# A GRU over 64 steps: sums of weights and of x made in another order, reloads one by one, and a last step with x taken in early

## The chip, the cores and the metric

One core of a Trainium2 chip. The metric is the device time of one execution in microseconds; of several runs the median counts.

## The reference

```python
def cell(h, x):
    gi = x @ W_ih + b_ih
    gh = h @ W_hh + b_hh
    i_r, i_z, i_n = jnp.split(gi, 3, axis=-1)
    h_r, h_z, h_n = jnp.split(gh, 3, axis=-1)
    r = jax.nn.sigmoid(i_r + h_r)
    z = jax.nn.sigmoid(i_z + h_z)
    n = jnp.tanh(i_n + r * h_n)
    h_new = (1.0 - z) * n + z * h
    return (h_new, h_new)
xs = jnp.swapaxes(inputs, 0, 1)
_, hs = jax.lax.scan(cell, initial_state, xs)
...
x = x + _L0_cond_ref(cond_2048, x, L0_cond_W_ih, L0_cond_W_hh, L0_cond_b_ih, L0_cond_b_hh)
```

x is 128 x 64 x 512 (batch, steps, width), the initial state 128 x 512, both weights 512 x 1536, all float32.

## The kernel before, in words

Batch is on the 128 partitions. Every operand of a matmul is split into a high part (rounded by ScalarE to the type that PE multiplies) and a low part (what is left, subtracted by VectorE or GpSimd), and a product is three matmuls: high x high, high x low, low x high. Each has 512 columns.

A step has a part for the state and a part for x. The state's part is 36 matmuls, in the order reset gate, new gate, update gate (`state_step`), into the banks ps_r, ps_hn, ps_z. It starts when the low part of the transposed state, hT_lo, is there. From one state to the next runs this chain: reset gate (ScalarE, L570), times the new gate's sum and plus ps_in (VectorE, `reset_and_new`, L841 and L843), tanh (ScalarE, L574), `old_less_new` (VectorE, L853), `state_and_blocks` (VectorE: times the update gate L858, the state L860, transpose L807, nine block moves L815; ScalarE makes seven more), `round_state` on ScalarE, `split_state` (VectorE, L821: hT_lo in two halves), and the output `out_both` (VectorE, L871).

The part for x covers two steps at once, a pair. From pair 2 on (steps 4 and 5) it isn't done block by block but with 21 products of sums of x blocks (slots of l_hi and l_lo, up to `SUM_20`) and of sums of weight blocks ("factors", `FACTOR`, numbered 1 to 21). Steps 0 to 3 use plain blocks. The pauses of PE in the state's chain are filled with x's products: `first_window` and `second_window` of a pair, with `open_next`, `begin_next` and `share_next` for the next one.

The factors are made on the chip while steps 0 to 3 run. VectorE sums raw weight blocks in `raw` (`factor`, L905, and some part sums, L928, L931, L961, L962, L976), ScalarE rounds each (`round_piece`, L501), VectorE makes the low part (`low_piece`, L803). Sums overwrite raw blocks in place (`HOME`), so blocks have to be loaded again: four loads a second time, six a third time (`third_time`, SP, L262), these in one burst in step 1's place on SP's queue, behind the low parts of all nine factors of the list `EARLY`:

```python
                if u == 1:
                    for n in EARLY:
                        sp.wait_ge(w_lo_ready[PF[n]], 1)
                    for at in third_time:
                        load_again(at)
```

The nine factors of the list `LATE` follow in steps 2 and 3, and their last part (`rest_of_factors`: two sums and five low parts) in VectorE's step 4. GpSimd makes the sums of x for every pair (`sums_of_first_group`, `sums_of_other_groups`), their low parts (`low_left`), the low parts of the first four steps' x (`low_x`), and one bias sum (L769).

Nothing schedules the work: every engine runs its instructions in the order in which its function writes them, and waits on semaphores. SP's queue carries all loads and stores but the first x, which ScalarE's queue loads. At the start PE runs 13 warm-up matmuls on zeros, then `first_reset_products`, the first 12 matmuls, each waiting for the high or low part that it uses. The last step (`last_step`) updates the state in halves: times the update gate (L997), the state (L1000), plus x (L1003), each half stored as it is done.

Of the kernel before, what the change touches and what calls it, by code (L numbers as in the profile page):

```python
# [5 lines left out]
P = 128  # L6
UNROLL = 4
B = 32
VECTOR_MOVES = 9
WARM_UP = 13  # L10
GATE_R, GATE_Z, GATE_N = range(3)
# [23 lines left out]
def build(nc, x_t, x_last, cond, cond_t, w_ih, w_hh, b_ih, b_hh, out_t):  # L35
# [16 lines left out]
    with ExitStack() as ctx:  # L52
# [59 lines left out]
        def blocks(of, first, count=2):  # L112
# [14 lines left out]
                16: (GATE_R, 2), 1: (GATE_Z, 0), 3: (GATE_Z, 1),  # L127
# [13 lines left out]
        second_time = ((GATE_R, 0), (GATE_R, HC), (GATE_Z, 0), (GATE_Z, HC))  # L141
        third_time = ((GATE_Z, 0), (GATE_R, 0), (GATE_Z, HC), (GATE_R, HC), (GATE_N, 0), (GATE_N, 3))
        loaded_again = {at: sem(f"loaded_again{at[0]}{at[1]}") for at in third_time}
# [22 lines left out]

        x0_hi_ready = sem("x0_hi_ready")
# [45 lines left out]
        h_less_n_ready = sem("h_less_n_ready")  # L213
        z_part_ready = sem("z_part_ready")
# [29 lines left out]
        def _(sp):  # L244
# [14 lines left out]
            def load_again(at):  # L259
                g, c = at  # L260
                count = 1 if c % HC else HC
                sp.dma_start(blocks(raw, RAW[at], count), rows((w_ih, c, c + count, g))).then_inc(loaded_again[at], 16)  # L262
# [28 lines left out]
            for u in range(UNROLL):  # L291
                step(u, u, True)
                if u == 1:
                    for n in EARLY:
                        sp.wait_ge(w_lo_ready[PF[n]], 1)
                    for at in third_time:
                        load_again(at)
# [14 lines left out]
        def _(pe):  # L312
# [103 lines left out]
            def first_reset_products(out, s, hi_ready, lo_ready):  # L416
# [7 lines left out]

                pe.wait_ge(hi_ready, 1)
                part(0, l_hi, w_hi, hi=1, first=True)
                part(1, l_hi, w_hi, hi=2)
                part(0, l_hi, w_lo, lo=1)
# [3 lines left out]
                part(2, l_hi, w_hi, hi=3)  # L432
                part(1, l_hi, w_lo, lo=1)
                part(2, l_lo, w_hi)
                part(3, l_hi, w_hi, hi=4)
                part(3, l_lo, w_hi)
                part(2, l_hi, w_lo, lo=1)
                part(3, l_hi, w_lo, lo=1)

            first_reset_products(ps_r0, 0, x0_hi_ready, x0_lo_ready)  # L440
            first_reset_products(ps_r1, 1, x1_hi_ready, x1_lo_ready)
# [28 lines left out]
            state_step(2, ps_r0, ps_z0)  # L470
            pe.wait_ge(seed_r1_ready, 1)
# [3 lines left out]
            open_next(2, waits=True)  # L475
# [19 lines left out]
        def _(act):  # L495
            act.dma_start(x_raw[:, 0, :], x_t[0, :, :]).then_inc(x_loaded[0], 16)
# [105 lines left out]
            round_x(3, 1, x1_hi_ready)  # L602
            reset_gate(1, ps_r1)
            act.wait_ge(r_ready, 2)
            seed(ps_r1, BIAS_R, seed_r1_ready)
            for n in EARLY[:6]:
# [4 lines left out]
            round_piece(PF[16])  # L611
            new_state(1)

            for n in EARLY[7:]:
                round_piece(PF[n])
# [4 lines left out]
            round_left(0, 2, 1, 0)  # L620
            new_gate(2)
# [15 lines left out]
            keep_p3(2, first=True)  # L637
            new_state(2)
# [5 lines left out]
            for n in LATE[:3]:  # L644
                round_piece(PF[n])
            reset_gate(3, ps_r1)
            for n in LATE[3:6]:
# [3 lines left out]
            keep_chain_16(2, first=True)  # L651
            new_state(3)

            def first_step(p, turn, k, first=False, more=True):
# [11 lines left out]
                if first:  # L666
                    for n in LATE[6:]:
                        round_piece(PF[n])
# [397 lines left out]
```

## Time and profile before

| | |
|---|---|
| median of 3 runs | 1038.98 us (1037.84 to 1039.11) |
| the profiled execution | 1039.52 us, of which the span is 1037.7 us |
| PE | 1024.5 us busy, 4359 matmuls |
| VectorE | 680.5 us busy, 1444 instructions |
| ScalarE | 541.8 us busy, 1234 instructions |
| GpSimd | 294.5 us busy, 475 instructions |
| the chain that ended last | PE 92%, VectorE 4%, DMA 1%, ScalarE 1% |

All times of the profile are from the start of the span. A busy PE is not PE at its peak: matmuls overlap, and their ends are modelled. So the rate is read from the starts of neighbouring matmuls, and a pause from the gap between starts. Steps 0 to 3 end at about 92 us; the pairs of the loop and the last step follow.

### The profile page before, as it was taken

What the parts mean: (1) busy time and instruction counts of PE and PEld (TensorE: products, weight loads), DVE (VectorE), ACT (ScalarE), POOL (GpSimd) and SP (SyncE); (2) the same over time, 40 slices, a digit from 0 to 9 for tenths busy, and PEclk for the clock granted to TensorE, in tenths of its full rate; (3) what the DMA queues carried; (4) which work ended last, traced back from release to release, by engine and by line L of the source; (5) the groups of instructions that cost most, each with busy time, mean ns of one, the idle gap of its engine ahead of it and who ended that gap; (6) DMA issues with size and microseconds to landing.
All of it is one profiled execution on the core that took longest, in us unless ns stands there. A gap on an engine that the chain in (4) does not pass through costs nothing.

```text
span 1037.7 us, 13762 instructions
## 1 busy us (share of the span) xinstructions
PE 1024.5 (99%) x4359; PEld 820.0 (79%) x4359; DVE 680.5 (66%) x1444; ACT 541.8 (52%) x1234; POOL 294.5 (28%) x475
## 2 busy tenths in 40 slices
PE   9989999999999999999999999999999999999997
PEld 6877888888888888888888888888888888888885
DVE  6979666665755765756656666657557657566565
ACT  7644555554545545545545555545455455455452
POOL 2233223223233233233232232232332332332320
PEclk9999999999999999999999999999999999999999
DMA  9240101101001011011011011010010110110100
GB/s 323 84 144 29 41 21 41 33 29 40 30 30 40 25 36 40 20 40 40 20 40 40 20 40 40 20 40 31 30 40 26 35 40 20 40 40 20 40 31 21
DMA packets 24938, 45.87 MB, mean 44 GB/s; under 512 B 2508, under 2 KB 2764, under 8 KB 24920
## 3 DMA queue, kind: packets, MB, share of 16 engines
q1 hardware_dynamic: 24776, 45.39, 13.1%
q10 hardware_dynamic: 144, 0.26, 0.1%
q8 instruction: 9, 0.15, 0.1%
q14 instruction: 9, 0.07, 0.0%
HBM read 28.86 MB, written 16.78 MB: 44 GB/s over the span
## 4 chain that ended last, share of the span: by engine, by line
PE 92%; DVE 4%; DMA 1%; ACT 1%; issue 0%; POOL 0%; SPq 0%; DVEq 0%; ACTq 0%
PE ps_r L314 37%; PE ps_z L314 25%; PE ps_hn L314 16%; PE ps_in L314 8%; PE ps_g L314 6%; DVE w_lo L803 1%; DMA raw<-w_ih 1%; DMA x_raw<-x_t 1%; DVE hT L815 1%; ACT w_hi L501 0%; DVE raw L905 0%; DVE scratch L858 0%; DVE h L860 0%; DVE hT_blocks L807 0%; DVE hT_lo L821 0%
## 5 line engine op out<-in xcount | busy, mean ns | idle before, releaser
L712 POOL TENSOR_TENSOR l_lo<-sums,l_hi 128x256 fp32r<-128x256 f32 (+1 forms) x90 | 91.5, 1017 | 368.8 <-ACT l_hi L501 368.8
L501 ACT ACTIVATE hT<-hT_blocks 32x128 f32<-32x128 f32 x441 | 135.5, 307 | 65.2 <-DVE hT_blocks L807 60.9
L841 DVE TENSOR_TENSOR scratch<-scratch,ps_hn 128x512 f32<-128x512 f32 x64 | 44.0, 687 | 160.2 <-PE ps_hn L314 159.3
L574 ACT ACTIVATE scratch<-scratch 128x512 f32<-128x512 f32 x64 | 40.5, 633 | 177.2 <-DVE scratch L843 177.2
L815 DVE COPY hT<-hT_blocks 32x128 f32<-32x128 f32 x567 | 123.9, 219 | 8.9
L314 PE MATMUL ps_r<-w_hi,l_hi 128*128 128x512 f32 x316 | 125.1, 396 | 0.8 <-DVE w_lo L803 0.8
L314 PE MATMUL ps_r<-w_lo,l_hi 128*128 128x512 f32 x316 | 124.8, 396 | 0.4 <-DVE w_lo L803 0.4
L314 PE MATMUL ps_r<-w_hi,l_lo 128*128 128x512 f32 x316 | 124.7, 396 | 0.0
L314 PE MATMUL ps_r<-wh_hi,hT_hi 128*128 128x512 f32 x256 | 102.9, 402 | 4.7 <-DVE hT_lo L821 4.7
L314 PE MATMUL ps_r<-wh_lo,hT_hi 128*128 128x512 f32 x256 | 102.4, 400 | 0.0
L314 PE MATMUL ps_r<-wh_hi,hT_lo 128*128 128x512 f32 x256 | 102.3, 399 | 0.0
L314 PE MATMUL ps_z<-wh_hi,hT_lo 128*128 128x512 f32 x256 | 101.3, 396 | 0.0
L314 PE MATMUL ps_z<-wh_hi,hT_hi 128*128 128x512 f32 x256 | 101.3, 396 | 0.0
L314 PE MATMUL ps_z<-wh_lo,hT_hi 128*128 128x512 f32 x256 | 101.3, 396 | 0.0
L314 PE MATMUL ps_hn<-wh_hi,hT_hi 128*128 128x512 f32 x256 | 101.3, 396 | 0.0
L314 PE MATMUL ps_hn<-wh_lo,hT_hi 128*128 128x512 f32 x256 | 101.3, 396 | 0.0
L314 PE MATMUL ps_hn<-wh_hi,hT_lo 128*128 128x512 f32 x256 | 101.3, 396 | 0.0
L739 POOL TENSOR_TENSOR sums<-x_raw,sums 128x128 f32<-128x128 f32 x30 | 14.0, 467 | 280.2 <-PE ps_r L314 272.7
L712 POOL TENSOR_TENSOR l_lo<-x_raw,l_hi 128x256 fp32r<-128x256 f32 (+1 forms) x94 | 73.3, 780 | 28.8 <-ACT l_hi L501 28.8
L501 ACT ACTIVATE l_hi<-sums 128x256 fp32r<-128x256 f32 (+1 forms) x90 | 46.8, 520 | 63.0 <-POOL sums L743 48.0
L570 ACT ACTIVATE scratch<-ps_r 128x512 f32<-128x512 f32 x64 | 38.2, 597 | 73.0 <-PE ps_r L314 73.0
L821 DVE TENSOR_TENSOR hT_lo<-hT,hT_hi 128x256 fp32r<-128x256 f32 x128 | 48.7, 421 | 40.9 <-ACT hT_hi L501 40.9
(110 smaller groups left out, 2169.0 us busy)
## 6 DMA issues: line engine op xcount, KB each, us to landing
x_raw<-x_t SPq DMA_DIRECT2D x63, 256.0 KB, 2.6
out_t<-out_both SPq DMA_DIRECT2D x63, 256.0 KB, 2.1
raw<-w_ih SPq DMA_DIRECT2D x13, 512.0 KB, 6.4
raw<-w_hh SPq DMA_DIRECT2D x4, 512.0 KB, 9.8
raw<-w_ih SPq DMA_DIRECT2D x5, 256.0 KB, 4.7
out_both<-w_hh SPq DMA_DIRECT2D x1, 512.0 KB, 8.2
scratch<-w_hh SPq DMA_DIRECT2D x1, 512.0 KB, 9.0
x_raw<-x_t ACTq DMA_DIRECT2D x1, 256.0 KB, 4.4
```

Of the source, the lines that this page charges most:

```text
L314: return nc.tensor.matmul(out[:, :], a, w, start=first, stop=last, skip_group_check=True)
L501: return nc.scalar.activation(to, what, ACT.Copy)
L570: nc.scalar.activation(n_gate, bank_[:, :], ACT.Sigmoid).then_inc(r_ready, 1)
L574: nc.scalar.activation(n_gate, n_gate, ACT.Tanh).then_inc(n_ready, 1)
L712: return tt(to, what, hi.bitcast(f32), sub)
L739: tt(sums[:, SUM_16, :], x_chunks[:, x1 + 2, :], sums[:, SUM_2, :], sub).then_inc(sum_16_ready, 1)
L803: tt(lo, what, hi.bitcast(f32), sub).then_inc(w_lo_ready[n], 1)
L815: last = nc.vector.tensor_copy(to, what)
L821: tt(hT_lo[:, halves[k]], hT[:, halves[k]], hT_hi[:, halves[k]].bitcast(f32), sub).then_inc(hT_lo_ready[k], 1)
L841: tt(n_gate, n_gate, ps_hn[:, :], mult).then_inc(r_ghn_ready, 1)
```

## The change

It has these parts.

1. *Weight sums.* Two raw blocks, z[1] and n[3], are no longer overwritten by early sums: factor 1 and 3 get other homes, and factor 4 (z[1] + r[1]) is made first and used for factor 3. So (Z, 0) isn't loaded a third time, and (R, 0) only its first block.
2. *Reloads.* Each of the five third loads waits for the low parts of its own readers alone (`freed_by`); two go out in step 0's place on SP's queue, three in step 1's.
3. *VectorE and ScalarE in steps 1 to 4.* Sums, roundings and low parts of the factors move to earlier places; `rest_of_factors` is gone, and two low parts (5 and 18) are left in step 4. VectorE takes over from GpSimd the low part of step 3's x, the bias sum, and all nine sums of x of the third pair (`sums_of_third_pair`). GpSimd keeps `low_left` of that pair, behind two new waits on `hn_sum_ready`.
4. *PE in step 2:* `open_next` stands ahead of the plain products of step 3 and no longer behind them.
5. *The first x* comes in two loads (the first 128 columns, then 384); ScalarE rounds the first, then weight block 0, then the rest; the first products stand in another order.
6. *The last step:* eight matmuls into the unused bank ps_g (`FILLING`) ahead of its state products; x is added to the new gate early, and the output is made directly.

```diff
+FILLING = 8
...
-                16: (GATE_R, 2), 1: (GATE_Z, 0), 3: (GATE_Z, 1),
+                16: (GATE_R, 2), 1: (GATE_N, 3), 3: (GATE_Z, 3),
...
-        third_time = ((GATE_Z, 0), (GATE_R, 0), (GATE_Z, HC), (GATE_R, HC), (GATE_N, 0), (GATE_N, 3))
+        third_time = {(GATE_N, 0): 2, (GATE_R, 0): 1, (GATE_Z, HC): 2, (GATE_R, HC): 2, (GATE_N, 3): 1}
+
+        freed_by = {(GATE_N, 0): (17, 10), (GATE_R, 0): (12,), (GATE_Z, HC): (3, 11), (GATE_R, HC): (16, 15),
+                    (GATE_N, 3): (1,)}
...
+            def load_third_time(at):
+                for n in freed_by[at]:
+                    sp.wait_ge(w_lo_ready[PF[n]], 1)
+                load_again(at, third_time[at])
...
+                if u == 0:
+                    load_third_time((GATE_N, 0))
+                    load_third_time((GATE_R, 0))
                 if u == 1:
-                    for n in EARLY:
-                        sp.wait_ge(w_lo_ready[PF[n]], 1)
-                    for at in third_time:
-                        load_again(at)
+                    load_third_time((GATE_Z, HC))
+                    load_third_time((GATE_R, HC))
+                    load_third_time((GATE_N, 3))
...
             state_step(2, ps_r0, ps_z0)
+            open_next(2, waits=True)
             pe.wait_ge(seed_r1_ready, 1)
             plain(ps_r1, 1, GATE_R)
             pe.wait_ge(seed_in_ready, 3)
             plain(ps_in, 1, GATE_N).then_inc(second_inputs_done, 1)
-            open_next(2, waits=True)
...
                 second_window(p, more, waits)
+                if not more:
+                    for n in range(FILLING):
+                        nc.tensor.matmul(ps_g[:, :], l_hi[:, 0, :], w_hi[:, 0, :], start=True, stop=True,
+                                         skip_group_check=True)
...
-            act.dma_start(x_raw[:, 0, :], x_t[0, :, :]).then_inc(x_loaded[0], 16)
+            act.dma_start(x_raw[:, 0, 0:P], x_t[0, :, 0:P]).then_inc(x0_head_loaded, 16)
+            act.dma_start(x_raw[:, 0, P:], x_t[0, :, P:]).then_inc(x_loaded[0], 16)
...
+            act.wait_ge(x0_head_loaded, 16)
+            copy(l_hi[:, 0, :], x_raw[:, 0, 0:P]).then_inc(x0_head_ready, 1)
+            round_piece(PR[0])
             act.wait_ge(x_loaded[0], 16)
-            copy(l_hi[:, plain_slots[0], :], x_raw[:, 0, :]).then_inc(x0_hi_ready, 1)
-            for n in PR:
+            copy(l_hi[:, 1:C, :], x_raw[:, 0, P:]).then_inc(x0_hi_ready, 1)
+            for n in PR[1:]:
                 round_piece(n)
...
-            low_x(3, x1_hi_ready, x1_lo_ready, 2)
-            pool.wait_ge(seed_z0_ready, 1)
-            pool.wait_ge(bias_kept, 4)
-            tt(bias[:, BIAS_Z, :], bias[:, BIAS_Z, :], bias[:, BIAS_R, :], add).then_inc(bias_z_ready, 1)
-
-            sums_of_first_group(2, 1, 0)
+            pool.wait_ge(hn_sum_ready, 3)
             low_left(0, 2, 0)
-
-            pool.wait_ge(second_inputs_done, 2)
-            sums_of_other_groups(2, 0)
+            pool.wait_ge(hn_sum_ready, 4)
             low_left(1, 2, 0)
...
-            for n in EARLY[1:]:
+            for n in (3, 11, 16, 15, 1, 21):
                 low_piece(PF[n])
+            sums_of_third_pair()
+            dve.wait_ge(loaded_again[GATE_N, 0], 16)
+            factor(9, n_[0], z[0], sub)
+            dve.wait_ge(loaded_again[GATE_R, 0], 32)
+            factor(8, z[0], r[0], add)
             dve.wait_ge(first_inputs_done, 2)
             reset_and_new(2)
...
                 tt(h_less_n, h[:, :], n_gate, sub).then_inc(h_less_n_ready, 1)
+                dve.wait_ge(x_last_loaded, 16)
+                tt(n_gate, n_gate, x_raw[:, 0, :], add).then_inc(n_and_x_ready, 1)
                 dve.wait_ge(h_less_n_ready, T)
-                dve.wait_ge(x_last_loaded, 16)
+                dve.wait_ge(n_and_x_ready, 1)
...
-                    tt(h[:, cols], n_gate[:, cols], h_less_n[:, cols], add).then_inc(h_ready, 1)
-                for k, cols in enumerate(halves):
-                    dve.wait_ge(h_ready, T + k)
-                    tt(out_sb[1][:, cols], h[:, cols], x_raw[:, 0, cols], add).then_inc(out_ready, 1)
+                    tt(out_sb[1][:, cols], n_gate[:, cols], h_less_n[:, cols], add).then_inc(out_ready, 1)
```

Where the order moves. First, VectorE between the output of step 1 and the new state of step 2. Before (w_lo is the low part of a factor, raw a sum of weight blocks, scratch the gates, loaded_again the reloads by gate and block):

```order
L871 TENSOR_TENSOR out_both<-hT,x_raw 128x512 [waits moved_by_scalar,moved_by_vector]
L803 TENSOR_TENSOR w_lo<-raw,w_hi 128x512 [waits w_hi_ready] x8
L841 TENSOR_TENSOR scratch<-scratch,ps_hn 128x512 [waits hn_sum_ready,r_ready,first_inputs_done]
L843 TENSOR_TENSOR scratch<-scratch,ps_in 128x512 [waits r_ghn_ready]
L905 TENSOR_TENSOR raw<-raw 128x512 [waits loaded_again00,loaded_again10]
L853 TENSOR_TENSOR scratch<-h,scratch 128x512 [waits n_ready]
L905 TENSOR_TENSOR raw<-raw 128x512 [waits loaded_again02,loaded_again12]
L905 TENSOR_TENSOR raw<-raw 128x512
L905 TENSOR_TENSOR raw<-raw 128x512 [waits loaded_again20]
L858 TENSOR_TENSOR scratch<-scratch 128x512 [waits z_ready,h_less_n_ready]
```

And in the changed kernel (L926 to L941 are the sums of x; six more of the same kind are left out):

```order
L887 TENSOR_TENSOR out_both<-hT,x_raw 128x512 [waits moved_by_scalar,moved_by_vector]
L819 TENSOR_TENSOR w_lo<-raw,w_hi 128x512 [waits w_hi_ready] x6
L926 TENSOR_TENSOR sums<-x_raw 128x128 [waits x_loaded0]
L928 TENSOR_TENSOR sums<-x_raw 128x128 [waits x_loaded1]
...
L941 TENSOR_TENSOR sums<-sums,x_raw 128x128 [waits l_sum_ready1]
L921 TENSOR_TENSOR raw<-raw 128x512 [waits loaded_again20]
L921 TENSOR_TENSOR raw<-raw 128x512 [waits loaded_again00]
L857 TENSOR_TENSOR scratch<-scratch,ps_hn 128x512 [waits hn_sum_ready,r_ready,first_inputs_done]
L859 TENSOR_TENSOR scratch<-scratch,ps_in 128x512 [waits r_ghn_ready]
L993 TENSOR_TENSOR raw<-raw 128x512
L869 TENSOR_TENSOR scratch<-h,scratch 128x512 [waits n_ready]
L921 TENSOR_TENSOR raw<-raw 128x512 [waits loaded_again02,loaded_again12]
```

Two low parts left this place, nine sums of x and two sums of weights came in ahead of the reset gate, and between it and the state's row stand one sum, then four and one more, instead of one and three.

Second, VectorE ahead of the reset gate of step 4. Before:

```order
L882 TENSOR_TENSOR ps_in<-ps_in,raw 128x512 [waits first_inputs_done,chain_16_kept]
L884 TENSOR_TENSOR raw<-ps_z,raw 128x512 [waits chain_1_kept]
L886 TENSOR_TENSOR ps_z<-ps_z,raw 128x512 [waits z0_part_ready]
L905 TENSOR_TENSOR raw<-raw 128x512 [waits part_sum_ready]
L905 TENSOR_TENSOR raw<-raw 128x512
L803 TENSOR_TENSOR w_lo<-raw,w_hi 128x512 [waits w_hi_ready] x5
L841 TENSOR_TENSOR scratch<-scratch,ps_hn 128x512 [waits hn_sum_ready,r_ready,in_whole]
```

And in the changed kernel:

```order
L898 TENSOR_TENSOR ps_in<-ps_in,raw 128x512 [waits first_inputs_done,chain_16_kept]
L900 TENSOR_TENSOR raw<-ps_z,raw 128x512 [waits chain_1_kept]
L902 TENSOR_TENSOR ps_z<-ps_z,raw 128x512 [waits z0_part_ready]
L819 TENSOR_TENSOR w_lo<-raw,w_hi 128x512 [waits w_hi_ready] x2
L857 TENSOR_TENSOR scratch<-scratch,ps_hn 128x512 [waits hn_sum_ready,r_ready,in_whole]
```

Both sums and three of the five low parts are gone from here; they stand in steps 2 and 3.

## Rows read from the trace of the kernel before

**Rows 1.** Waits of PE over the whole span: for whom, us in total, times, longest us.

```profile
PE ps_r L314 <- DVE hT_lo L821: 4.7, 2, 2.7
PE ps_r L314 <- DVE w_lo L803: 1.3, 2, 0.8
PE ps_g L414 <- DVE hT_blocks L824: 1.2, 1, 1.2
PE ps_g L314 <- DVE ps_in L849: 1.0, 1, 1.0
```

**Rows 2.** The chain that ended last, in the loop.

```profile
123.09 2.80 PE ps_z L314 x12
```

**Rows 3.** Windows: us, busy us of PE, PEld, DVE, ACT, POOL, clock, DMA share, GB/s.

```profile
74.86:78.00 3.14, 3.14 (x8) 2.52 (x9) 3.14 (x5) 3.14 (x7) 1.45 (x1) 0.53 0.40 111
...
92.00:104.00 12.00, 10.16 (x43) 7.59 (x42) 10.50 (x16) 5.61 (x13) 6.51 (x8) 1.00 0.12 44
...
1023.20:1026.60 3.40, 3.40 (x9) 2.65 (x9) 1.35 (x3) 0.00 (x0) 0.00 (x0) 0.51 0.23 82
```

**Rows 4.** Timeline of PE: start us, us, instruction, count, idle before and its releaser.

```profile
71.76 0.40 PE L314 MATMUL ps_g<-w_hi,l_lo 128*128 128x512 f32 x1
74.86 0.79 PE L314 MATMUL ps_r<-wh_hi,hT_hi 128*128 128x512 f32 x1 [2.71 <-DVE hT_lo L821]
...
1022.46 0.50 PE L314 MATMUL ps_r<-wh_hi,hT_hi 128*128 128x512 f32 x1 [1.98 <-DVE hT_lo L821]
```

**Rows 5.** Timeline of VectorE in steps 1 and 2, with the same columns.

```profile
36.44 6.16 DVE L905 TENSOR_TENSOR raw<-raw 128x512 f32<-128x512 f32 x6
...
43.59 0.69 DVE L841 TENSOR_TENSOR scratch<-scratch,ps_hn 128x512 f32<-128x512 f32 x1 [0.39 <-PE ps_hn L314]
...
51.95 0.76 DVE L821 TENSOR_TENSOR hT_lo<-hT,hT_hi 128x256 fp32r<-128x256 f32 x2
...
53.23 4.90 DVE L803 TENSOR_TENSOR w_lo<-raw,w_hi 128x512 fp32r<-128x512 f32 x8
60.39 0.69 DVE L841 TENSOR_TENSOR scratch<-scratch,ps_hn 128x512 f32<-128x512 f32 x1 [2.26 <-PE ps_hn L314]
```

**Rows 6.** Waits of VectorE in the first 110 us.

```profile
DVE raw L905 <- DMA raw<-w_ih: 3.8, 2, 2.4
```

**Rows 7.** The chain that ended last, 58 to 75 us: start us, us, what.

```profile
59.67 7.11 DMA raw<-w_ih
```

**Rows 8.** Page, costliest groups: busy us, mean ns of one, idle before.

```profile
L815 DVE COPY hT<-hT_blocks 32x128 f32<-32x128 f32 x567 | 123.9, 219 | 8.9
...
L821 DVE TENSOR_TENSOR hT_lo<-hT,hT_hi 128x256 fp32r<-128x256 f32 x128 | 48.7, 421 | 40.9 <-ACT hT_hi L501 40.9
```

**Rows 9.** Timeline of VectorE in step 4.

```profile
92.57 0.69 DVE L882 TENSOR_TENSOR ps_in<-ps_in,raw 128x512 f32<-128x512 f32 x1
...
101.66 0.68 DVE L841 TENSOR_TENSOR scratch<-scratch,ps_hn 128x512 f32<-128x512 f32 x1
```

**Rows 10.** Timeline of GpSimd to 140 us.

```profile
5.94 1.28 POOL L712 TENSOR_TENSOR l_lo<-x_raw,l_hi 128x512 fp32r<-128x512 f32 x1 [1.80 <-ACT l_hi L501]
...
56.46 2.00 POOL L730 TENSOR_TENSOR sums<-x_raw 128x128 f32<-128x128 f32 x1 [15.01 <-DMA x_raw<-x_t]
...
76.55 1.82 POOL L712 TENSOR_TENSOR l_lo<-sums,l_hi 128x640 fp32r<-128x640 f32 x1 [4.50 <-ACT l_hi L501]
78.33 1.19 POOL L712 TENSOR_TENSOR l_lo<-x_raw,l_hi 128x256 fp32r<-128x256 f32 x1
```

**Rows 11.** Timeline of VectorE in the last step.

```profile
1032.12 0.69 DVE L991 TENSOR_TENSOR scratch<-h,scratch 128x512 f32<-128x512 f32 x1 [0.70 <-ACT scratch L574]
1033.23 0.76 DVE L997 TENSOR_TENSOR scratch<-scratch 128x256 f32<-128x256 f32 x2 [0.42 <-ACT scratch L689]
```

**Rows 12.** The chain that ended last, first 10 us.

```profile
6.35 1.43 DVE w_lo L803
```

**Rows 13.** Timeline of VectorE in the loop.

```profile
124.59 0.76 DVE L821 TENSOR_TENSOR hT_lo<-hT,hT_hi 128x256 fp32r<-128x256 f32 x2 [0.70 <-ACT hT_hi L501]
```

More of the change, by code:

```diff
@@ L257, in load_piece, with load_again @@
                 sp.dma_start(to, rows(source)).then_inc(w_loaded[n], 16)
-            def load_again(at):
+            def load_again(at, count):
                 g, c = at
-                count = 1 if c % HC else HC
                 sp.dma_start(blocks(raw, RAW[at], count), rows((w_ih, c, c + count, g))).then_inc(loaded_again[at], 16)
@@ L423, in part @@
                     add_product(out, a[:, s * C + c, :], parts[:, PLAIN[GATE_R, c], :], **flags)
+                pe.wait_ge(head_ready, 1)
+                part(0, l_hi, w_hi, hi=1, first=True)
+                part(0, l_hi, w_lo, lo=1)
                 pe.wait_ge(hi_ready, 1)
-                part(0, l_hi, w_hi, hi=1, first=True)
                 part(1, l_hi, w_hi, hi=2)
-                part(0, l_hi, w_lo, lo=1)
+                part(1, l_hi, w_lo, lo=1)
+                part(2, l_hi, w_hi, hi=3)
                 pe.wait_ge(lo_ready, 1)
@@ L602, in _ @@
             round_x(3, 1, x1_hi_ready)
+            for n in EARLY[:5]:
+                round_piece(PF[n])
             reset_gate(1, ps_r1)
@@ L605, in _ @@
             seed(ps_r1, BIAS_R, seed_r1_ready)
-            for n in EARLY[:6]:
+            for n in EARLY[5:8]:
                 round_piece(PF[n])
@@ L610, in _ @@
             seed(ps_in, BIAS_IN, seed_in_ready)
-            round_piece(PF[16])
+            round_piece(PF[3])
             new_state(1)
-            for n in EARLY[7:]:
-                round_piece(PF[n])
             reset_gate(2, ps_r0)
@@ L637, in _ @@
             keep_p3(2, first=True)
+            round_piece(PF[13])
+            round_piece(PF[14])
             new_state(2)
@@ L643, in _ @@
             round_left(1, 2, 1, 0)
-            for n in LATE[:3]:
+            for n in (20, 9, 8):
                 round_piece(PF[n])
             reset_gate(3, ps_r1)
-            for n in LATE[3:6]:
+            for n in (7, 5):
                 round_piece(PF[n])
@@ L651, in _, with first_step @@
             keep_chain_16(2, first=True)
+            round_piece(PF[18])
             new_state(3)
-            def first_step(p, turn, k, first=False, more=True):
+            def first_step(p, turn, k, more=True):
                 t = 2 * p
@@ L695, in _ @@
             for k in range(2):
-                first_step(2 + k, 1, k, first=k == 0)
+                first_step(2 + k, 1, k)
                 second_step(2 + k, 1, k)
@@ L999, in last_step, with first_step @@
                     dve.wait_ge(z_part_ready, T + k)
-                    tt(h[:, cols], n_gate[:, cols], h_less_n[:, cols], add).then_inc(h_ready, 1)
-                for k, cols in enumerate(halves):
-                    dve.wait_ge(h_ready, T + k)
-                    tt(out_sb[1][:, cols], h[:, cols], x_raw[:, 0, cols], add).then_inc(out_ready, 1)
-            def first_step(p, k, base, first=False):
+                    tt(out_sb[1][:, cols], n_gate[:, cols], h_less_n[:, cols], add).then_inc(out_ready, 1)
+            def first_step(p, k, base, low=()):
                 first_wholes(p, k)
-                if first:
-                    rest_of_factors()
+                for n in low:
+                    low_piece(PF[n])
                 dve.wait_ge(in_whole, 2 * p - 3)
@@ L1022, in _ @@
             for k in range(2):
-                first_step(2 + k, k, UNROLL, first=k == 0)
+                first_step(2 + k, k, UNROLL, low=(5, 18) if k == 0 else ())
                 second_step(2 + k, k, UNROLL)
```

90 lines of the change are left out of this document (54 added, 36 removed).

## The prediction

> **What bounds the kernel now.** I read the waits of PE over the whole span first [rows 1]. The reader is to see that in 1037.7 us PE is kept waiting six times only: 2.7 and 2.0 us for the low part of the state (hT_lo), 1.3 us in two waits for low parts of weights, 1.0 us for the opened new-gate bank (ps_in), 1.2 us at the very start for the memset. Everything else is matmuls in a row at 0.233 us each (2.80 us for 12 [rows 2]). So a change of this size can win only from these pauses, from what they do to the clock, and from the tail after the last matmul; the loop from about 110 us on can win nothing. Then the clock [rows 3]: the granted clock is 0.53 (the 1.2 GHz level) in the 3.14 us after the first long pause and 0.51 in 3.40 us shortly after the last one, against 1.00 from 92 to 104 us, where PE is idle for 12.00 - 10.16 = 1.84 us in two pauses of 0.8 and 1.0. So the two long pauses cost about 3.14 x (1 - 0.53) = 1.48 us and 3.40 x (1 - 0.51) = 1.67 us beside the idle time itself. The PE timeline [rows 4] gives the places: the last matmul before the first pause starts at 71.76, so PE is free at 71.99 and goes on at 74.86; in the last step it waits from 1020.3 to 1022.46. Then VectorE between steps 1 and 2 [rows 5], because it makes hT_lo.
>
> **First pause (72 us).** In the trace the new state of step 2 is late because VectorE stands still for 3.8 us in two waits for reloaded raw weights [rows 6], in the middle of the chain. The reloads are issued in one burst behind nine low parts, and the one that decides is issued at 59.67 and needs 7.11 us [rows 7].
>
> The change takes these waits apart. Two blocks aren't reloaded a third time, and five loads instead of six go out as their own readers finish: (N,0) and (R,0) behind the low parts made in step 1 (done when the row at 51.95 starts), the other three behind the first five of the low parts that start at 53.23, so by 53.23 + 5 x 0.61 = 56.3 at the latest (0.61 is 4.90/8 [rows 5]). Even with the burst's 7.11 us they land by 63.4; the first two of these three, which step 2 needs, go out by 55.7 and land by 62.8, and VectorE asks for them four instructions behind the reset gate of step 2, at about 63.1 by the sum below. SP has new waits ahead of the store of step 1, but the low parts that they ask for are older than that output, and those behind it hold back only the store of step 2, a whole step later. Price on SP: nothing.
>
> Now VectorE's sum. Step 1: from 36.44 to the reset gate of step 1 it gets eleven 512-column instructions instead of seven (GpSimd's subtraction of x and its bias sum among them). Six took 6.16 us there while GpSimd was reading the same memory; eight took 4.90 us later. With GpSimd idle in that stretch, 36.44 + 11 x 0.61 = 43.15, before the 43.59 at which PE's sum lets it go on anyway [rows 5]. So step 1 isn't later. Step 2: six low parts from 53.23, to 56.9. Then the nine sums of x, eight of them 128 columns wide. No row of VectorE has this shape: the 32x128 copies at 0.22 us are the lower bound (2.0 us for nine), the 256-column subtraction at 0.42 us plus 0.04 us to a dependent one the upper (4.1 us) [rows 8]. I take 0.29 us, the straight line through 0.69 (512 columns) and 0.42 (256): 2.6 us, to 59.5. Two sums of weights more, to 60.7, where PE's sum was ready at 60.4: the reset gate starts 0.3 late. In step 1 it took 51.95 - 43.59 = 8.36 us from there to the start of hT_lo, with two sums in between; step 2 now has six, 4 x 0.61 = 2.4 more: 60.7 + 10.8 = 71.5, plus 0.42 + 0.05 for the first half, 71.97. PE is free at 71.99. So the pause is gone, with nothing to spare; with the upper bound 1.5 us of it remain. **Term: -2.71 and -1.48 us.**
>
> The Trainium skill ("VectorE: DVE Perf Modes", section on the trn2 errata) speaks against such a step: each VectorE instruction pays a fixed cost, so small ones should be avoided. It gives (N + 151)/0.96 GHz for an fp32 tensor_tensor, an estimate of 0.29 us for 128 columns and 2.6 us for the nine; the trace agrees with the formula where it has rows (0.42 us for 256 columns).
>
> **Second pair of pauses (101 and 104 us).** Here VectorE is the late one: from 92.57 it does three wholes, two sums and five low parts, in part waiting for ScalarE, and comes to the reset gate of step 4 at 101.66 [rows 9]. Two low parts are left there now; the others lie in steps 2 and 3. Five instructions at 0.61 to 0.69 are about 3.3 us, so 95.9, 5.8 us earlier in its own step. PE waited 1.84 us for the two results. **Term: -1.84 us.** What moves into step 3 replaces work of the same count (eight instructions ahead of opening the chain in both versions) and finds no reload to wait for. ScalarE's roundings move with it; it is busy 5.61 us of 12.00 there [rows 3], and waits for PE's and VectorE's results the rest of the time, which hides them.
>
> GpSimd gets two new waits: it subtracts the third pair's sums only once the state sums of step 2 and of step 3 are there. Behind the second one stands PE's first window, which follows 2.80 us of matmuls later. The two subtractions took 1.82 and 1.19 us in the trace [rows 10], with VectorE reading the same memory; at that place it works from PSUM now. PE's next first window comes 2.80 + 0.23 us after the last of the state sums starts, and that one is done after 0.40 us [rows 2, 4], which leaves GpSimd 2.6 us. 3.0 against 2.6 gives at most 0.4 us of waiting, at least none. I take 0.1.
>
> **The last step.** Eight matmuls of nobody's use are put where PE waited: 8 x 0.233 = 1.87 us, and the pause is 1.98 us by the profile [rows 1, 4], so they end before hT_lo is there. PE then never stops for long, and I expect the clock to be 1.00, as it is through the pauses of 0.8 and 1.0 us [rows 3]. **Term: -1.67 us** (bounds: 0 if the clock falls all the same, -1.67). After the last tanh the change puts x into the new gate early and drops the two half sums at the end: a pair of halves takes 0.76 us, the last of them 0.42, so 0.34 each and 0.68 for the pair that falls out. The new sum starts 0.6 us after 1032.12 and is done at 1033.45; the update products, which began at 1033.23, wait for it and begin about 0.25 later. **Term: -0.68 + 0.25 = -0.43 us** [rows 8, 11].
>
> **The first products.** ScalarE now rounds a quarter of x and weight block 0 before the rest of x, so the first low part (6.35 in the trace, 1.43 us long because GpSimd subtracts x at the same time [rows 10, 12]) comes early and alone. But PE's fourth product now waits for the second low part, and this one meets GpSimd's subtraction of x: about 1.3 us from 6.1, and in the trace VectorE ended 0.55 us behind GpSimd (7.78 against 7.22). That is 7.95. In the trace the third product waited for the first low part, to 7.82, so the fourth began at 8.05. I take 0; -0.7 if VectorE gets in first, +0.4 if the rest of x lands later than all of it did.
>
> **Sum:** -2.71 - 1.48 - 1.84 + 0.1 - 1.67 - 0.43 = -8.0 us. The profiled execution took 1039.52 us (span 1037.7), so 1031.5; it is 0.5 us above the median of 1038.98, which gives **1031.0 us**.
>
> **Rivals.**
> - *The nine small sums cost their upper bound.* Then hT_lo of step 2 is 1.5 us late at 72, and if the clock falls once more its 1.48 us are lost too: 1031.0 + 1.5 + 1.5 = 1034.0. For it: my sum leaves 0.02 us. Against: the line through two widths, and the same chain in step 1. They wait for x of step 5, which reached GpSimd at 56.46 [rows 10], 0.4 us before they start; a reload ahead of it on the queue is the other way into this case. Chance 0.17.
> - *The filling doesn't hold the clock,* or runs into the state's arrival: 1032.7. For it: it leaves 0.1 to 0.2 us. Against: full clock through the two shorter pauses. Chance 0.13.
> - *Time given back later:* PE comes 4 us earlier to step 3, and VectorE or GpSimd are then late there for what they hid so far. Price up to the 1.84 and 2.71 us: 1035.5. Chance 0.05.
> - *Slower, by the loop:* GpSimd's phase against VectorE is new after the third pair. In the loop hT_lo is ready at 124.59 + 0.42 + 0.05 = 125.06 and PE wants it at 123.09 + 2.80 = 125.89, a margin of 0.83 us [rows 2, 13]. If GpSimd fell on this chain in each pair and took 1.2 us of it, 0.37 us a pair over 29 pairs would be 10.7 us: 1041.7. It decides from 0.83 + 8/29 = 1.1 us on. Against: in the loop GpSimd waits for PE and ScalarE in each pair, which sets the phase anew. Chance 0.03.
>
> **The numbers.** The forecast has 0.62, with 1030.2 to 1032.0 of its own. With the first two rivals 0.92 lie between 1030.0 and 1034.0, where I cut the range at both ends' outer tails; that holds about 8 in 10. Differences under 0.2% (2.1 us) are no more than measuring this kernel can tell from no change. Faster by more than that: the first four cases almost whole, 0.94; within it 0.03; slower 0.03.
>
> **What would show it.** In the waits of PE: nothing over 0.5 us after the memset and the first products; clock 1.00 at 75 to 78 and in the last 15 us; five reloads with no VectorE wait behind them; nine small VectorE sums near 57 to 60 at 0.29 us; the reset gate of step 4 waiting for PE and not PE for it. I am wrong if PE still pauses over 1 us at 72, if 1023 to 1027 shows 0.5, or if the loop's pairs take more than their 135 x 0.233 = 31.5 us.

## The result, and the profile after

The changed kernel takes **1030.74 us** (median of 4 runs, 1030.53 to 1030.98), the kernel before 1038.41 us beside it (4 runs, 1037.49 to 1039.11). The ratio is 0.9926, 95% interval [0.9914, 0.9938]: faster by 7.7 us, where 1031.0 us had been predicted. The profiled execution took 1030.98 us, its span 1029.2 us, against 1039.52 and 1037.7 before.

The waits of PE over the whole span of the changed kernel (waited for, us in total, times, longest), which answer to [rows 1]:

```profile
PE ps_g L428 <- DVE hT_blocks L840: 1.2, 1, 1.2
PE ps_r L328 <- DVE w_lo L819: 1.1, 2, 0.9
PE ps_r L328 <- ACT w_hi L521: 0.2, 1, 0.2
```

The first line is the start-up memset, the other two are the first products. Both waits for hT_lo, the one for ps_in and the one for a late factor are gone. The windows (us, busy us of PE, PEld, DVE, ACT, POOL, clock, DMA share, GB/s) answer to [rows 3]:

```profile
70.00:78.00 8.00, 8.00 (x36) 6.45 (x35) 7.94 (x16) 6.66 (x15) 0.00 (x0) 1.00 0.23 66
84.00:104.00 20.00, 20.00 (x88) 16.09 (x87) 15.39 (x37) 12.74 (x33) 5.28 (x9) 1.00 0.08 27
...
1012.00:1016.00 4.00, 3.89 (x18) 2.82 (x17) 3.17 (x12) 3.21 (x10) 0.00 (x0) 1.00 0.02 4
1016.00:1024.00 8.00, 8.00 (x35) 6.46 (x36) 3.36 (x7) 1.38 (x3) 0.00 (x0) 1.00 0.09 33
```

PE is busy without a hole at both former places, and the granted clock is 1.00 (2.4 GHz) at each.

VectorE from step 1 to step 4, which answers to [rows 5, 9]:

```profile
36.68 3.09 DVE L921 TENSOR_TENSOR raw<-raw 128x512 f32<-128x512 f32 x5
...
43.84 0.69 DVE L857 TENSOR_TENSOR scratch<-scratch,ps_hn 128x512 f32<-128x512 f32 x1 [0.46 <-PE ps_hn L328]
...
53.48 3.69 DVE L819 TENSOR_TENSOR w_lo<-raw,w_hi 128x512 fp32r<-128x512 f32 x6
57.09 0.28 DVE L926 TENSOR_TENSOR sums<-x_raw 128x128 f32<-128x128 f32 x1
57.29 0.28 DVE L928 TENSOR_TENSOR sums<-x_raw 128x128 f32<-128x128 f32 x1
...
58.95 0.29 DVE L941 TENSOR_TENSOR sums<-sums,x_raw 128x128 f32<-128x128 f32 x1
59.17 1.28 DVE L921 TENSOR_TENSOR raw<-raw 128x512 f32<-128x512 f32 x2
60.64 0.69 DVE L857 TENSOR_TENSOR scratch<-scratch,ps_hn 128x512 f32<-128x512 f32 x1 [0.19 <-PE ps_hn L328]
...
71.32 0.76 DVE L837 TENSOR_TENSOR hT_lo<-hT,hT_hi 128x256 fp32r<-128x256 f32 x2
...
93.54 0.69 DVE L857 TENSOR_TENSOR scratch<-scratch,ps_hn 128x512 f32<-128x512 f32 x1 [2.05 <-PE ps_hn L328]
```

Nothing waits for a reload. The nine small sums begin about 0.20 us apart (0.33 behind the one of 256 columns) and take 2.08 us in all (57.09 to 59.17), so the reset gates of steps 1, 2 and 4 wait for PE, by 0.46, 0.19 and 2.05 us, and not PE for them. The first half of hT_lo is ready at 71.32 + 0.47 = 71.79, and PE wants it at 72.24: a margin of 0.45 us.

Where the 8.5 us between the two spans lie can be read from the starts of the same matmul in both traces (the first of the state's in a step) and, at the end, of h_less_n on VectorE:

| stretch | before | after | change |
|---|---|---|---|
| to step 1's state products | 20.89 | 21.14 | +0.25 |
| from there to step 3's | 53.97 | 51.10 | -2.87 |
| to step 4's | 16.91 | 15.40 | -1.51 |
| to the loop's end (ps_r, 1007.72 and 1001.14) | 915.95 | 913.50 | -2.45 |
| to the last step's | 14.74 | 14.73 | -0.01 |
| to h_less_n (1032.12 and 1023.97) | 9.66 | 8.10 | -1.56 |
| to the end of the span | 5.58 | 5.23 | -0.35 |

Each column is one execution, so single rows hold to some tenths only. The first row shows it: step 1's state products begin at 21.14 us here, and at 20.48 to 20.89 in seven other profiled executions with the same start (those of experiments 1 to 4, 6 and 7 below). In those seven ScalarE's first rounding, which waits for the first x, begins at 4.04 to 4.41 us; here the first x came later:

```profile
4.66 0.31 ACT L521 ACTIVATE l_hi<-x_raw 128x128 fp32r<-128x128 f32 x1 [1.48 <-DMA x_raw<-x_t]
```

The PE timeline of the changed kernel at the last step shows the filling: eight matmuls, and behind them the state's, of which the first begins 2.37 us behind the last product of x (1013.50).

```profile
1013.50 0.40 PE L328 MATMUL ps_r<-w_hi,l_lo 128*128 128x512 f32 x1
1013.74 2.03 PE L501 MATMUL ps_g<-w_hi,l_hi 128*128 128x512 f32 x8
1015.87 0.49 PE L328 MATMUL ps_r<-wh_hi,hT_hi 128*128 128x512 f32 x1
```

In the chain that ended last these 12 matmuls of ps_r took 4.62 us before and take 3.06 now, 1.56 less, which is the change of the table's row to h_less_n:

```profile
1022.46 4.62 PE ps_r L314 x12
...
1015.87 3.06 PE ps_r L328 x12
```

### The profile page after: what moved, and what is told of

Read it like the earlier page. It is cut to its first block, busy times and chain, and to the rows that moved or that the text cites. A ratio compares the mean times of both kernels' runs of the same rounds, so it can differ in the third digit from the quotient of the medians.

```text
span 1029.2 us, 13779 instructions
## 1 busy us (share of the span) xinstructions
PE 1022.0 (99%) x4367; PEld 819.1 (80%) x4367; DVE 676.8 (66%) x1453; ACT 542.4 (53%) x1235; POOL 282.6 (27%) x464
## 4 chain that ended last, share of the span: by engine, by line
PE 98%; DVE 1%; ACT 0%; DMA 0%; issue 0%; DVEq 0%; ACTq 0%
PE ps_r L328 39%; PE ps_z L328 26%; PE ps_hn L328 17%; PE ps_in L328 9%; PE ps_g L328 6%; DMA x_raw<-x_t 0%; ACT hT L521 0%; DVE w_lo L819 0%; DVE scratch L1039 0%; DVE hT_blocks L823 0%; DVE h L876 0%; DVE scratch L874 0%; DVE scratch L859 0%; DVE scratch L857 0%; DVE scratch L1033 0%
## 5 line engine op out<-in xcount | busy, mean ns | idle before, releaser
L736 POOL TENSOR_TENSOR l_lo<-x_raw,l_hi 128x256 fp32r<-128x256 f32 (+1 forms) x93 | 70.9, 763 | 19.0 <-ACT l_hi L521 19.0
```

Of the source, the lines that this page charges most:

```text
L736: return tt(to, what, hi.bitcast(f32), sub)
```

## The experiments

Each run undoes or changes one part; all but experiment 5 (which starts from the kernel before) start from the changed kernel, and times are set against its 1030.74 us unless said. They ran at other times than the changed kernel. The kernel before had a median of 1038.41 us beside that one and of 1038.54, 1037.97 and 1037.44 us beside the experiments, so a difference of a few tenths of a us is read from traces or left open.

**1. The reloads in one burst again** (`e2_burst`): the five loads go out behind the low parts of all early factors.

```diff
-                if u == 0:
+                if u == 1:
+                    for n in EARLY:
+                        sp.wait_ge(w_lo_ready[PF[n]], 1)
                     load_third_time((GATE_N, 0))
                     load_third_time((GATE_R, 0))
-                if u == 1:
                     load_third_time((GATE_Z, HC))
                     load_third_time((GATE_R, HC))
```

> The changed kernel, but its five reloads go out in one burst behind the low parts of all nine early factors, as before. Theory (the reload wait was the first pause): the burst starts near 57.3, its first block lands 4 to 5 us later, VectorE waits about 2.5 us for it at 59 and PE about 2 us at 72, with the clock near 0.5 behind that: 1030.7 + 2 + 1.5 = 1034.2. Rival (moving sums and low parts to other places was what removed the pause, the loads would be in time anyway): VectorE waits under 0.5 us, 1030.7 within 0.4.

Measured: 1032.70 us (1032.60 to 1034.11, 4 runs), 2.0 us more. VectorE waits for a reload again, and PE for hT_lo at 72 us (waits of VectorE to 110 us, then PE's over the span):

```profile
DVE raw L922 <- DMA raw<-w_ih: 2.2, 1, 2.2
```

```profile
PE ps_r L329 <- DVE hT_lo L838: 1.8, 1, 1.8
```

So the burst alone brings back a pause of 73.88 - 71.65 - 0.233 = 2.00 us, counted from the starts of matmuls, of the 2.87 before (74.86 - 71.76 - 0.233). The clock was 1.00 behind this pause in the profiled execution, so the 1.5 us expected for it are missing; the one execution of 1034.11 us lies 1.4 us above the other three, which is the size of the first clock term, and its mean clock over the span is 0.997 against their 0.999.

**2. The nine sums of x on GpSimd again** (`e6_gpsimd_sums`), with their places and waits of before. The edit also takes out the two new waits on `hn_sum_ready`, so `low_left` of that pair moves too.

```diff
-                pool.wait_ge(sum_1_ready, p - 2)
+                pool.wait_ge(sum_1_ready, p - 1)
...
-            pool.wait_ge(hn_sum_ready, 3)
+            sums_of_first_group(2, 1, 0)
             low_left(0, 2, 0)
-            pool.wait_ge(hn_sum_ready, 4)
+            pool.wait_ge(second_inputs_done, 2)
+            sums_of_other_groups(2, 0)
             low_left(1, 2, 0)
...
-            sums_of_third_pair()
```

> The changed kernel with the nine sums of x of the third pair back on GpSimd, with its waits as before. Theory (these sums weren't needed on VectorE for the gain: without them VectorE has 2.1 us more to spare ahead of the reset gate of step 2, and GpSimd's hold on the memory costs it less than that): PE doesn't wait at 72, 1030.7 within 0.3. Rival (GpSimd on the same memory was part of the first pause): VectorE's state chain of step 2 is 0.7 us longer as before (0.99, 0.84, 0.32 and 0.41 us where 0.69, 0.69, 0.22 and 0.22 are normal), its margin of about 0.45 us is used up, and PE waits 0.3 us or more: 1031.0 to 1031.5.

Measured: 1033.11 us (1032.94 to 1033.20, 4 runs), 2.4 us more, the most of all experiments and above both the theory's and the rival's figure. VectorE has 2.1 us of work less and is still late. PE's waits for the state, then VectorE's block moves of step 2 and its low parts behind them, then GpSimd in the same stretch:

```profile
PE ps_r L328 <- DVE hT_lo L838: 2.0, 2, 1.4
```

```profile
68.13 3.19 DVE L832 COPY hT<-hT_blocks 32x128 f32<-32x128 f32 x9
...
74.01 2.66 DVE L820 TENSOR_TENSOR w_lo<-raw,w_hi 128x512 fp32r<-128x512 f32 x2
```

```profile
69.25 0.46 POOL L763 TENSOR_TENSOR sums<-x_raw,sums 128x128 f32<-128x128 f32 x1 [8.17 <-PE ps_in L328]
...
71.20 0.46 POOL L770 TENSOR_TENSOR sums<-sums,x_raw 128x128 f32<-128x128 f32 x1
...
74.14 1.98 POOL L736 TENSOR_TENSOR l_lo<-sums,l_hi 128x640 fp32r<-128x640 f32 x1 [2.47 <-ACT l_hi L521]
```

PE waits twice, 0.63 us at 72 and 1.35 at 89; counted from starts that is 0.79 and 1.52, 2.3 of the 2.4 us. The two have different causes. At 72 the nine block moves take 3.19 us instead of 2.07 (in the changed kernel at 68.56) beside GpSimd's five sums. The longer pause at 89 follows from step 3's low parts beside `low_left`: the two low parts and the weight sum behind them take 3.73 us from start to start (74.01 to 77.74), where they take 1.81 in the changed kernel (73.20 to 75.01). There `low_left` comes at 78.09, behind its new wait:

```profile
78.09 1.57 POOL L736 TENSOR_TENSOR l_lo<-sums,l_hi 128x640 fp32r<-128x640 f32 x1 [16.06 <-PE ps_hn L328]
```

So what this part of the change saved isn't work, but GpSimd and VectorE in one memory while PE's next state depends on VectorE. How the 2.4 us divide between the move of the sums and the two waits isn't shown, since neither was undone alone; by the two pauses the place of `low_left` is the larger share.

**3. The last factors late again** (`e3_late_factors`): two sums and five low parts of weights stand in step 4, as before, and ScalarE's three roundings for them too.

```diff
+                if low:
+                    factor(18, r[3], r[1], add)
+                    factor(5, z[1], z[3], add)
                 for n in low:
                     low_piece(PF[n])
...
-                first_step(2 + k, k, UNROLL, low=(5, 18) if k == 0 else ())
+                first_step(2 + k, k, UNROLL, low=(9, 8, 7, 5, 18) if k == 0 else ())
```

> The changed kernel with factors 18 and 5, the low parts of 9, 8, 7, 5 and 18 and ScalarE's rounding of 7, 5 and 18 back in step 4, where they were before. Theory (VectorE's late arrival at the reset gate of step 4 made the pauses at 101 and 104): the gate starts about 3.5 us after PE's sum is there, PE waits 0.8 to 1.8 us in all, clock 1.00: 1031.5 to 1032.5. Rival (PE, with its first pause gone, or GpSimd's clashes decide there): PE waits under 0.3 us, 1030.7 within 0.3.

Measured: 1032.55 us (1032.36 to 1032.69, 4 runs), 1.8 us more, and PE's two pauses are there again, 0.47 us for a low part and 0.99 for ps_in (PE's waits over the span; the other wait for w_lo is one of the first products):

```profile
PE ps_g L328 <- DVE ps_in L865: 1.0, 1, 1.0
PE ps_r L328 <- DVE w_lo L819: 1.0, 2, 0.5
```

**4. No filling** (`e1_no_filling`).

```diff
-FILLING = 8
+FILLING = 0
```

> The changed kernel without its eight filling matmuls. Theory (the pause costs the clock): PE waits about 2.0 us again ahead of the last step's state products, the granted clock falls to about 0.5 behind it as before, and the time is 1.7 us longer, 1032.4. Rival (the clock is kept now because PE came to the last step with fewer pauses behind it): clock 1.00 there, time as the changed kernel's, 1030.7 within 0.3.

Measured: 1031.23 us, but of two kinds: 1030.31 and 1030.45, 1032.01 and 1032.08. The profiled execution is the one of 1030.45. It pauses for 1.97 us and goes on at full clock:

```profile
1015.34 0.50 PE L328 MATMUL ps_r<-wh_hi,hT_hi 128*128 128x512 f32 x1 [1.97 <-DVE hT_lo L837]
```

```profile
1012.00:1016.00 4.00, 2.03 (x9) 1.31 (x8) 3.17 (x13) 3.36 (x10) 0.00 (x0) 1.00 0.00 0
1016.00:1020.00 4.00, 4.00 (x19) 3.23 (x18) 1.43 (x3) 0.60 (x1) 0.00 (x0) 1.00 0.19 70
```

The two kinds are 1.67 us apart, as much as the clock term of the prediction, and the longer ones have a mean clock of 0.998 against 1.000. So the term has the size that was worked out, but only in some executions. No trace of a longer one is kept, so that the clock fell at this place in them is inferred from the size and the mean.

**5. The kernel before with the filling alone** (`e8_before_filling`).

```diff
+FILLING = 8
...
                 second_window(p, more, waits)
+                if not more:
+                    for n in range(FILLING):
+                        nc.tensor.matmul(ps_g[:, :], l_hi[:, 0, :], w_hi[:, 0, :], start=True, stop=True,
+                                         skip_group_check=True)
```

> The kernel before with nothing but the eight filling matmuls. Theory (a part of its own that needs no other): clock 1.00 in the last step, 1.7 us shorter than before, 1036.7. Rival (it holds only together with the other parts): under 0.5 us.

Measured: 1037.65 us (1037.48 to 1037.79, 10 runs) against 1037.97 us of before (1037.56 to 1039.52, 15 runs): ratio 0.9993 [0.9984, 1.0003]. The ten executions lie within 0.31 us, where those of before spread over 2.0. Seven of those 15 took over 1038.8 us, none of the ten here. The filling takes away the long executions and leaves the short ones as they are. A median of two groups jumps with their shares: the filling lowers it by 0.3 us here and by 0.5 in experiment 4, the means by 0.7 and 0.5, and none of these is 1.67. The profiled execution kept the first pause with a low clock behind it, and has full clock in the last step:

```profile
74.50:78.00 3.50, 3.38 (x10) 2.68 (x11) 3.50 (x6) 3.31 (x7) 1.68 (x1) 0.66 0.46 142
...
1023.00:1027.00 4.00, 4.00 (x19) 3.21 (x18) 1.30 (x3) 0.60 (x1) 0.00 (x0) 1.00 0.17 66
```

**6. Four matmuls of filling** (`e9_filling4`) **and twelve** (`e10_filling12`), by the same number.

> The changed kernel with 4 matmuls of filling instead of 8, so that PE pauses for about 1.0 us ahead of the last step instead of 2.0 us (none) or not at all (8). Theory (only a pause of about 2 us costs the clock, and only in some executions; pauses of 0.8 and 1.0 us cost nothing beside themselves, as at 101 and 104 us before): all executions within 0.5 us of each other, median 1030.7 within 0.3, no execution over 1031.5; clock 1.00 in the last step. Rival (any pause there costs the clock now and then): some executions 1.3 to 1.7 us above the others, as without filling.

> The changed kernel with 12 matmuls of filling instead of 8. Without filling the gap between the starts of the last x product and of the first state product is 2.37 us, so 9 at 0.233 us fit and 12 run past the arrival of the state. Theory (the filling is free up to there, and beyond it each costs its 0.233 us): 13 x 0.233 = 3.03 us between these starts, 0.66 later than with 8, of which 0.1 comes back because the state's first matmul no longer starts slowly: 1031.3 (1031.1 to 1031.5). Rival (the state's products are not what decides there, the chain behind them has slack): 1030.7, no difference.

Measured with four: 1030.60 us, 1030.32 to 1030.69 in 5 runs, none of the long kind; the kernel before took 1035.58 to 1039.39 us in 9 runs beside it (ratio 0.9932 [0.9919, 0.9946]). The 1035.58 lies 1.3 us below every other execution of that kernel; nothing kept explains it. PE pauses for 1.04 us and the clock is 1.00 behind it:

```profile
1015.49 0.50 PE L328 MATMUL ps_r<-wh_hi,hT_hi 128*128 128x512 f32 x1 [1.04 <-DVE hT_lo L837]
```

So half the filling does as well, as far as five executions can show. With twelve: 1031.12 us (1031.03 to 1031.28, 5 runs). The state's products begin 1016.07 - 1013.03 = 3.04 us behind the last product of x, as expected, instead of 2.37; the time is 0.4 us above the changed kernel's, at the lower edge of what was expected, and 0.5 above the four matmuls' beside it. Eight end before the state arrives, as the prediction had it, with one matmul's room.

**7. The last step's end as before** (`e5_old_end`): x joins the output at the very end again.

```diff
-                tt(n_gate, n_gate, x_raw[:, 0, :], add).then_inc(n_and_x_ready, 1)
...
-                    tt(out_sb[1][:, cols], n_gate[:, cols], h_less_n[:, cols], add).then_inc(out_ready, 1)
+                    tt(h[:, cols], n_gate[:, cols], h_less_n[:, cols], add).then_inc(h_ready, 1)
+                for k, cols in enumerate(halves):
+                    dve.wait_ge(h_ready, T + k)
+                    tt(out_sb[1][:, cols], h[:, cols], x_raw[:, 0, cols], add).then_inc(out_ready, 1)
```

> The changed kernel with the last step's end as before: the state in halves, then x added in halves. Theory: 0.4 us longer, 1031.2 (two halves of 0.34 us more on the path, 0.2 to 0.25 less waiting for the sum of the new gate and x). Rival (the end hangs on the output's stores, not on VectorE): no difference.

Measured: 1031.03 us (1030.72 to 1031.44, 5 runs), 0.3 us more. The two ranges overlap, so alone this says little. The trace says more: from h_less_n (1023.32) to the end of the span (1028.9) it is 5.58 us, as in the kernel before, where the changed kernel needs 5.23. So the term is 0.35 us in the traces.

**8. The first x in one load again** (`e4_old_start`), with the roundings and the first products in their order of before.

```diff
-            act.dma_start(x_raw[:, 0, 0:P], x_t[0, :, 0:P]).then_inc(x0_head_loaded, 16)
-            act.dma_start(x_raw[:, 0, P:], x_t[0, :, P:]).then_inc(x_loaded[0], 16)
+            act.dma_start(x_raw[:, 0, :], x_t[0, :, :]).then_inc(x_loaded[0], 16)
```

> The changed kernel with the first x in one load, ScalarE's first roundings and PE's first products as before. Theory (the new start is 0.25 us worse, since PE's fourth product waits to 8.31 against 8.05 before, and the loss runs through to the end): 0.2 to 0.3 us shorter, 1030.45. Rival (the start is hidden by later waits): no difference.

Measured: 1030.72 us (1030.63 to 1030.89, 5 runs): no difference. The part of the change that splits the load is worth nothing as it stands.

**9. VectorE makes the low part of the first x** (`e7_first_x_on_vector`), behind its second low part of a weight, and GpSimd doesn't; ScalarE rounds block 1 before the rest of x.

```diff
+            round_piece(PR[1])
             act.wait_ge(x_loaded[0], 16)
             copy(l_hi[:, 1:C, :], x_raw[:, 0, P:]).then_inc(x0_hi_ready, 1)
-            for n in PR[1:]:
+            for n in PR[2:]:
                 round_piece(n)
...
-            low_x(0, x0_hi_ready, x0_lo_ready, 1)
...
-            for n in PR:
+            low_piece(PR[0])
+            low_piece(PR[1])
+            dve.wait_ge(x0_hi_ready, 1)
+            tt(l_lo[:, plain_slots[0], :], x_raw[:, 0, :], l_hi[:, plain_slots[0], :].bitcast(f32), sub
+               ).then_inc(x0_lo_ready, 1)
+            for n in PR[2:]:
                 low_piece(n)
```

> The changed kernel, but VectorE makes the low part of the first x, behind the second low part of the weights, GpSimd doesn't, and ScalarE rounds weight block 1 ahead of the rest of x. Theory (PE's wait to 8.31 is GpSimd holding the memory while VectorE's second low part waits, 1.44 us instead of 0.69): the fourth product starts near 6.9 to 7.2 and PE is about 1.2 us ahead from there; loads and low parts of the state's weights are in time for most of it: 0.8 to 1.2 us shorter, 1029.5 to 1029.9. Rival (the loads of the first weights set the pace from 10 to 25 us): the gain is given back there, 1030.7 within 0.3.

Measured: **1029.89 us** (1029.77 to 1030.06, 5 runs), ratio to before 0.9916 [0.9902, 0.9929]: 0.85 us below the changed kernel, and the shortest of all. First VectorE at the start of the changed kernel, then here:

```profile
5.52 0.69 DVE L819 TENSOR_TENSOR w_lo<-raw,w_hi 128x512 fp32r<-128x512 f32 x1 [4.36 <-ACT w_hi L521]
6.83 2.63 DVE L819 TENSOR_TENSOR w_lo<-raw,w_hi 128x512 fp32r<-128x512 f32 x3 [0.62 <-ACT w_hi L521]
```

```profile
5.09 1.38 DVE L819 TENSOR_TENSOR w_lo<-raw,w_hi 128x512 fp32r<-128x512 f32 x2 [3.93 <-ACT w_hi L521]
6.39 0.68 DVE L845 TENSOR_TENSOR l_lo<-x_raw,l_hi 128x512 fp32r<-128x512 f32 x1
```

The second low part is done at 6.47 us instead of 8.27, and all of PE's waits but the memset's are gone. Three things add up in these 1.80 us. The low part itself takes 0.69 us instead of 1.44, because GpSimd no longer subtracts beside it (0.75). It starts 1.05 us earlier, because ScalarE rounds its block sooner, and because the first x landed earlier in this execution: ScalarE's first rounding begins at 4.23 us and not at 4.66, which is no work of the edit (0.43). In the same way step 1's state products begin at 20.19 us, 0.95 ahead of the changed kernel's profiled execution, but 0.5 ahead of the mean of the seven others with its start (20.70). So the edit gives PE about 0.5 us in the traces and 0.85 in the medians, and costs VectorE 0.60. How much of it is GpSimd's absence and how much the order of the roundings isn't shown.

## Why the prediction came out, and where its terms were off

The number was 1031.0 us, within 0.3 us of the 1030.74 measured, and every step happened. The terms didn't all have the size or the meaning given to them.

- **First pause, -2.71 and -1.48.** Right in the mechanism and nearly so in size: -2.87 and -1.51 in the table. The reloads were most of the pause, not all of it: their burst alone brings back 2.00 us (experiment 1), and GpSimd's sums beside the block moves, which the prediction didn't count as a cause, bring back 0.79 without any reload wait (experiment 2). VectorE's sum said 71.97 for hT_lo and 71.99 for PE; they came at 71.79 and 72.24. The nine small sums took 2.1 us and not 2.6, since each of 128 columns lasts 0.28 us but the next one begins 0.20 after its start. (One of the nine has 256 columns, so the prediction's own line gives 2.7.) So the rival of the small sums at their upper bound was far off. The duration itself is as the Trainium skill has it ("VectorE: DVE Perf Modes", the section on the trn2 errata, an estimate of 0.29 us from its formula), and the trace agrees with 0.28. Its advice against small instructions isn't tested: no run has the same sums on VectorE in fewer instructions.
- **Second pair, -1.84.** Mis-sized: -2.45 in the table. The step that failed is "PE waited 1.84 us for the two results". The profile's idle time starts at the modelled end of the last matmul, 0.40 us behind its start, while the next one would have started after 0.233, so each pause is 0.17 us longer than its row says; and behind a pause the first matmul keeps the next one waiting 0.31 to 0.34 us. By starts, the two pauses cost 101.28 - 100.04 - 0.233 = 1.01 and 103.91 - 102.52 - 0.233 = 1.16 us, and 0.08 and 0.11 for the slow firsts: 2.36. The front part had said that a pause is read from starts; the sum then didn't do it. PE before:

```profile
100.04 0.40 PE L314 MATMUL ps_z<-wh_hi,hT_lo 128*128 128x512 f32 x1
101.28 0.47 PE L314 MATMUL ps_r<-w_hi,l_hi 128*128 128x512 f32 x1 [0.84 <-DVE w_lo L803]
101.59 0.39 PE L314 MATMUL ps_r<-w_lo,l_hi 128*128 128x512 f32 x1
...
102.52 0.40 PE L314 MATMUL ps_r<-w_hi,l_lo 128*128 128x512 f32 x1
103.91 0.50 PE L314 MATMUL ps_g<-w_hi,l_hi 128*128 128x512 f32 x1 [1.00 <-DVE ps_in L849]
104.25 0.40 PE L314 MATMUL ps_g<-w_lo,l_hi 128*128 128x512 f32 x1
```

Experiment 3 bears the reading out. Its two pauses are 0.47 and 0.99 us by their rows, 0.64 and 1.16 by starts, and 1.98 with the slow firsts; from step 4's state products to step 5's it takes 105.45 - 87.38 = 18.07 us against 103.74 - 87.64 = 16.10, 1.97 more.

- **Last step, -1.67.** This is the step that was wrong as a statement about the median. The mechanism is right, and the profiled execution gained 1.56. But experiments 4 and 5 show that a pause of 2 us costs the clock in some executions only; the profiled execution of before, the longest of the four that the prediction had, was one of them. In the median the filling was worth 0.3 and 0.5 us in the two pairs of runs. That a profiled execution lies 0.5 us above the median should have been read as a sign of it: the prediction carried that difference on as an offset instead of asking which term it belongs to.
- **GpSimd's new waits, +0.1.** None: its two subtractions behind them take 2.26 us (78.09 to 80.35), no longer than the same pair in the loop (1.57 and 0.74), and the 2.6 us are enough.
- **The tail, -0.43.** -0.35 in the traces.
- **The first products, 0.** None in the times (experiment 8); the +0.25 of the table is the late first x of that execution. As feared, the second low part met GpSimd's subtraction: PE waited 0.89 us for it, and experiment 9 shows what was left there. (The fourth product of before began at 8.16 us, not at the prediction's 8.05.)

By terms the traces say -8.5 where the sum had -8.0, the pauses making most of the difference; the medians say -7.7, because the last clock term isn't in every execution. The two errors are of opposite sign, and part of the closeness of 1031.0 is owed to that: it is luck.

One term stands in the sum rightly but may be no price by itself: the clock behind the first pause, -1.48. In experiment 5 the profiled execution still had the first pause and a low clock behind it, and yet three of its ten executions with a mean clock of 1.000 took 1037.48 to 1037.69 us and seven with less took 1037.60 to 1037.79. In the kernel before, VectorE is late in step 4 anyway [rows 9], so PE would wait longer at 101 us for whatever it doesn't lose at 75. I read it so that -1.48 could only be won together with -1.84. Experiment 1 fits that: there step 4's pauses are gone, and the one execution with a lower mean clock is 1.4 us longer. No run fills the first pause alone, so it isn't shown.

## What to carry to other kernels

Before pricing a pause from one profile, look at the spread of the kernel's times: a term that holds in some executions only shows there as two groups, and belongs into the median with its share. Read pauses from starts of matmuls, not from the idle column. And where VectorE carries the chain that PE waits for, look at what GpSimd does in the same memory beside it: taking an operation over from GpSimd, or letting it wait, can make VectorE faster although its work doesn't shrink. Here the instructions beside GpSimd lost 1.1 and 1.9 us (experiment 2) and 0.75 us (experiment 9).

## What the runs showed of the hardware

- The clock behind a pause of PE of 2.0 us fell to the 1.2 GHz level in the profile of before and stayed at 2.4 GHz in that of experiment 4, at the same place with the same work around it; it also stayed there behind the 1.84 us of experiment 1. What decides between the two is open. With shorter pauses (0.5 and 1.0 us in experiment 3, 1.04 us in experiment 6) the executions of one kernel lie within 0.4 us of each other, and their profiles show 1.00.
- GpSimd and VectorE in one memory: a low part on VectorE took 1.44 us (6.83 to 8.27) beside GpSimd's subtraction of 1.28 us (6.43 to 7.71) and 0.69 alone. The Trainium skill ("SBUF — State Buffer", the section on the two separate sides) describes a lock that one of the two holds for a whole instruction; the trace agrees in that VectorE ended 0.56 us behind GpSimd, a little less than the 0.69 of its instruction alone. Nine short moves beside five sums of GpSimd lost 1.12 us (experiment 2), and no instruction of GpSimd's was longer for it (0.46 us for 128 columns, as in the loop).
